# Routing weights of a mixture of experts repeated by DMA through DRAM in place of selection matmuls

### Which function is being tuned?

```python
x = x + tanh(g_xattn[0]) * xattn(layernorm(x), ctx_1024, Wq, Wk, Wv)
x = x + tanh(g_ffn[0]) * ffn(layernorm(x), w_gate, w1_e, w3_e, w2_e, w1_s, w3_s, w2_s)

def ffn(x, ...):                       # x: 1024 tokens of 128
    weights, idx = _gate(x, w_gate)    # sigmoid, two best groups, four best experts, normalised
    combine = (one_hot(idx, 16) * weights[..., None]).sum(1)      # token x expert
    g = silu(einsum('th,efh->tef', x, w1_e))
    u = einsum('th,efh->tef', x, w3_e)
    routed = einsum('tef,ehf,te->th', g * u, w2_e, combine)
    return routed + silu(x @ w1_s.T) * (x @ w3_s.T) @ w2_s.T
```

### What does the change do?

The copied weights go to a DRAM tensor `comb_rows` (16 rows of 1024). From there 16 DMAs a half, two for each routed step, bring each row back repeated over 64 partitions into `spread`, which lies in the space of the values of the first three batches. The selection matrix, its construction and the selection matmuls are gone, as is the split of the weights in two parts. The two PSUM banks that the repeated weights used become third buffers of h1 and h3, and silu is written over h1 in PSUM (for the shared steps and the last one into SBUF). VectorE now multiplies h3 by the weights first and by silu then. The routing of the first half stands earlier on VectorE, the logits and exponentials ahead of the first pair of the last batch; the routing of the second half ends one step earlier, and the product of step 8 no longer stands ahead of it. `turn_comb` is earlier in both halves and writes to another bank. GpSimd makes the low part of the weights in three pieces instead of one, and VectorE makes the high part of w2 earlier.

```diff
@@ -64,10 +64,13 @@
 SPLIT_RING = 4
+H_RING = 3
 LAG = 3
+W_PIECES = 3
 
...
 LOGITS3 = TURN_Y3 + 1
+COMB1 = 9
 WARM = (8, 2, 1)
@@ -135,8 +138,7 @@
         comb = sb("comb", [P, HTILES, P])
-        combT = sb("combT", [P, TOKENS], F32R)
-        sel = sb("sel", [P, EXPERTS * HIDDEN], F32R)
+        combT = sb("combT", [P, TOKENS])
         z_hi = sb("z_hi", [P, SPLIT_RING, BANK], F32R)
@@ -157,11 +159,15 @@
         early = probs[:, 0, :, :].rearrange("p a b -> p (a b)")
-        silu = [early[:, k * BANK:(k + 1) * BANK] for k in (0, 1)]
-        gated = [early[:, k * BANK:(k + 1) * BANK] for k in (2, 3)]
+        silu_shared = early[:, 0:BANK]
+        scaled = [early[:, k * BANK:(k + 1) * BANK] for k in (1, 2)]
         z = [early[:, k * BANK:(k + 1) * BANK] for k in (4, 5)] + [cT[:, 0, 0:BANK]]
         out_sb = xnT
-        sel_raw = xn[:, :, :].rearrange("p a b -> p (a b)")
+        routed_tiles = FT - 1
+        spread = cN[:, 0:BATCHES - 1, :].rearrange("p a b -> p (a b)")[:, 0:routed_tiles * BANK]
+        spread = spread.rearrange("p (t w) -> p t w", w=BANK)
+
+        comb_rows = nc.dram_tensor("comb_rows", (EXPERTS, TOKENS), F32).ap()
 
@@ -169,9 +175,8 @@
         ps_m = ps_x[:, 3, :]
-        h1 = [ps_s[:, 0, :], ps_s[:, 1, :]]
-        h3 = [ps_s[:, 2, :], ps_s[:, 3, :]]
-        spread = [ps_t[:, 0, :], ps_t[:, 1, :]]
+        h1 = [ps_s[:, 0, :], ps_s[:, 1, :], ps_t[:, 0, :]]
+        h3 = [ps_s[:, 2, :], ps_s[:, 3, :], ps_t[:, 1, :]]
         acc = [ps_o, ps_m]
@@ -181,11 +186,12 @@
         l_w = [sem(f"l_w{k}") for k in range(3)]
+        l_rows = sem("l_rows")
+        l_spread = [sem(f"l_spread{k}") for k in range(FT - 1)]
         s_fill = sem("s_fill")
...
         s_consts = sem("s_consts")
-        s_sel = sem("s_sel")
         s_tg = sem("s_tg")
@@ -231,9 +237,8 @@
         s_h3 = sem("s_h3")
-        s_spread = sem("s_spread")
         s_silu = sem("s_silu")
-        s_gated = sem("s_gated")
+        s_scaled = sem("s_scaled")
         s_z = sem("s_z")
@@ -298,6 +303,9 @@
             return slice(t * P, (t + 1) * P)
+
+        def silu_at(i):
+            return silu_shared if is_shared(i) or i == STEPS - 1 else h1[i % H_RING]
 
@@ -343,8 +351,26 @@
                         sp.dma_start(w_raw[:, k, :], w).then_inc(l_w[k], 16)
-            sp.wait_ge(s_wlo, 1)
+            sp.wait_ge(s_wlo, W_PIECES)
             sp.dma_start(w_raw[:, 0, :], w2T).then_inc(l_w[2], 16)
+            def spread_rows(h):
+                sp.wait_ge(s_combT_sb, h + 1)
+                if h == 0:
+                    sp.wait_ge(s_oT, BATCHES - 1)
+                cols = slice(h * HTOK, (h + 1) * HTOK)
+                sp.dma_start(comb_rows[:, cols], combT[0:EXPERTS, cols]).then_inc(l_rows, 16)
+                sp.wait_ge(l_rows, 16 * (h + 1))
+                for t in range(routed_tiles):
+                    if h >= 1:
+                        sp.wait_ge(s_z, FT * (h - 1) + t + 2)
+                    for n in range(2):
+                        e = 2 * t + n
+                        sp.dma_start(spread[n * HIDDEN:(n + 1) * HIDDEN, t, :],
+                                     comb_rows[e:e + 1, cols].broadcast_to([HIDDEN, HTOK])
+                                     ).then_inc(l_spread[t], 16)
+
+            spread_rows(0)
+            spread_rows(1)
             for n in range(PIECES * HALVES):
@@ -378,8 +404,10 @@
                 pool.wait_ge(s_whi, k + 1)
-                nc.gpsimd.tensor_tensor(w_lo[:, k, :], w_raw[:, k % 2, :], w_hi[:, k, :].bitcast(F32),
-                                        ALU.subtract).then_inc(s_wlo, 1)
+                w = WCOLS // W_PIECES
+                for m in (slice(n * w, (n + 1) * w) for n in range(W_PIECES)):
+                    nc.gpsimd.tensor_tensor(w_lo[:, k, m], w_raw[:, k % 2, m], w_hi[:, k, m].bitcast(F32),
+                                            ALU.subtract).then_inc(s_wlo, 1)
 
@@ -390,15 +418,6 @@
 
-            sel3 = sel_raw.rearrange("p (e f) -> p e f", f=HIDDEN)
-            pool.wait_ge(s_xT, NGROUP)
-            nc.gpsimd.memset(sel_raw, 0.0).then_inc(s_fill, 1)
-            pool.wait_ge(s_fill, 3)
-            nc.gpsimd.affine_select(out=sel3, in_=sel3, compare_op=ALU.not_equal, fill=1.0, base=0,
-                                    pattern=[[-1, EXPERTS], [0, HIDDEN]], channel_multiplier=1).then_inc(s_fill, 1)
-            pool.wait_ge(s_fill, 4)
-            nc.gpsimd.affine_select(out=sel3, in_=sel3, compare_op=ALU.not_equal, fill=1.0, base=-EXPERTS,
-                                    pattern=[[-1, EXPERTS], [0, HIDDEN]], channel_multiplier=1).then_inc(s_fill, 1)
             w_low(0)
@@ -503,10 +522,9 @@
                     act.wait_ge(s_turn, PAIRS * (BATCHES - 1))
-                if i >= 2:
-                    act.wait_ge(s_z, i - 1)
                 for m in pieces(i):
-                    nc.scalar.activation(silu[i % 2][:, m], h1[i % 2][:, m], ACT.Silu).then_inc(s_silu, 1)
+                    to = silu_at(i)
+                    nc.scalar.activation(to[:, m], h1[i % H_RING][:, m], ACT.Silu).then_inc(s_silu, 1)
 
@@ -516,7 +534,7 @@
                 act.wait_ge(s_combT, h + 1)
-                nc.scalar.copy(combT[:, h * HTOK:(h + 1) * HTOK], ps_t[:, 0, :]).then_inc(s_combT_sb, 1)
+                nc.scalar.copy(combT[:, h * HTOK:(h + 1) * HTOK], ps_m).then_inc(s_combT_sb, 1)
 
@@ -547,20 +565,20 @@
             first = PAIRS * (BATCHES - 1)
+            move_logits(1)
+            exp_logits(0)
             move_pair(first)
-            move_logits(1)
             move_pair(first + 1)
-            exp_logits(0)
             move_o(2)
...
             move_pair(first + 4)
+            move_comb(0)
             move_y(2)
             z_high(0)
+            move_o(3)
             move_logits(2)
-            move_o(3)
-            move_comb(0)
             for i in range(2, STEPS):
@@ -572,7 +590,7 @@
                     z_high(i - 1)
-                if i == FT:
+                if i == COMB1 - 1:
                     move_comb(1)
@@ -754,11 +772,8 @@
                         dve.wait_ge(s_combT, h)
-                    nc.vector.tensor_tensor(comb[:, :, 0:EXPERTS].bitcast(F32R), r_w[:], bc(r_winv[:], EXPERTS),
-                                            ALU.mult)
-                    route(nc.vector.tensor_tensor(r_w[:], r_w[:], bc(r_winv[:], EXPERTS), ALU.mult))
-                    nc.vector.tensor_tensor(comb[:, :, EXPERTS:2 * EXPERTS], r_w[:], comb[:, :, 0:EXPERTS],
-                                            ALU.subtract).then_inc(s_comb, 1)
+                    nc.vector.tensor_tensor(comb[:, :, 0:EXPERTS], r_w[:], bc(r_winv[:], EXPERTS),
+                                            ALU.mult).then_inc(s_comb, 1)
 
@@ -774,31 +789,41 @@
 
-            def gate(i):
-
+            def z_free(i):
                 if i >= Z_RING:
...
                     dve.wait_ge(s_zlo, done)
+
+            def gate_shared(i):
+
+                z_free(i)
                 dve.wait_ge(s_h3, i + 1)
+                dve.wait_ge(s_silu, i + 1)
+                nc.vector.tensor_tensor(z[i % Z_RING], silu_at(i), h3[i % H_RING], ALU.mult).then_inc(s_z, 1)
+
+            def combine(i):
+
+                h, t = i // FT, i % FT - 1
+                dve.wait_ge(s_h3, i + 1)
+                dve.wait_ge(l_spread[t], 32 * (h + 1))
+                if i >= 3:
+                    dve.wait_ge(s_z, i - 1)
+                for m in pieces(i):
+                    nc.vector.tensor_tensor(scaled[i % 2][:, m], h3[i % H_RING][:, m], spread[:, t, m],
+                                            ALU.mult).then_inc(s_scaled, 1)
+                z_free(i)
                 for n, m in enumerate(pieces(i)):
                     dve.wait_ge(s_silu, i + n + 1)
-                    if is_shared(i):
-                        nc.vector.tensor_tensor(z[i % Z_RING][:, m], silu[i % 2][:, m], h3[i % 2][:, m],
-                                                ALU.mult).then_inc(s_z, 1)
-                    else:
-                        nc.vector.tensor_tensor(gated[i % 2][:, m], silu[i % 2][:, m], h3[i % 2][:, m],
-                                                ALU.mult).then_inc(s_gated, 1)
-
-            def combine(i):
-
+                    dve.wait_ge(s_scaled, routed_steps(i) + n)
+                    nc.vector.tensor_tensor(z[i % Z_RING][:, m], silu_at(i)[:, m], scaled[i % 2][:, m],
+                                            ALU.mult).then_inc(s_z, 1)
+
+            def gate(i):
                 if is_shared(i):
-                    return
-                for n, m in enumerate(pieces(i)):
-                    dve.wait_ge(s_gated, routed_steps(i) + n)
-                    dve.wait_ge(s_spread, routed_steps(i))
-                    nc.vector.tensor_tensor(z[i % Z_RING][:, m], gated[i % 2][:, m], spread[i % 2][:, m],
-                                            ALU.mult).then_inc(s_z, 1)
+                    gate_shared(i)
+                else:
+                    combine(i)
 
```

(84 more changed lines are left out.)

### What did one profiled run look like?

How to read it: one execution, slowest core, us unless ns; L and a number is a source line. 1 busy time by engine, 2 the same in 40 slices (tenths; PEclk the granted TensorE clock), 3 DMA queues, 4 the chain that set the end, 5 groups by cost and what they waited for, 6 DMA issues and landing times.

```text
span 123.1 us, 1927 instructions
## 1 busy us (share of the span) xinstructions
PE 112.3 (91%) x584; PEld 94.7 (77%) x584; DVE 92.9 (75%) x259; ACT 65.7 (53%) x144; POOL 50.2 (41%) x45
## 2 busy tenths in 40 slices
PE   5989989979969999999999998969998969999990
PEld 5879968949959889798988887848875748888860
DVE  2678878808998639896799994898999958766442
ACT  4255997476359182747583335328954265644500
POOL 2241903199934806230250230182453547566400
PEclk9999999999999999999999999999999999999999
DMA  3997699950033000000000000000000000020002
GB/s 105 334 367 235 258 413 426 409 204 7 0 66 134 0 0 0 0 0 0 5 0 0 0 3 0 0 0 0 5 0 0 0 0 3 0 88 3 5 0 85
DMA packets 4067, 9.71 MB, mean 79 GB/s; under 512 B 852, under 2 KB 2520, under 8 KB 4056
## 3 DMA queue, kind: packets, MB, share of 16 engines
q1 hardware_dynamic: 3768, 9.45, 20.7%
q10 hardware_dynamic: 288, 0.13, 0.4%
HBM read 9.06 MB, written 0.52 MB: 78 GB/s over the span
## 4 chain that ended last, share of the span: by engine, by line
PE 37%; DVE 33%; DMA 11%; issue 7%; ACT 7%; POOL 2%; DVEq 1%; ACTq 0%
DMA cT<-in_ctxT 9%; PE ps_x L962 6%; PE ps_s L892 5%; PE ps_s L894 5%; PE ps_s L893 5%; DVE attn_scale L663 4%; DVE chunk_max L637 3%; PE ps_x L946 3%; DVE y L683 3%; DVE stats L599 2%; PE ps_x L1041 2%; DMA x_sb<-in_x 2%; PE ps_x L1062 2%; POOL rstd L366 2%; PE ps_x L1064 2%
## 5 line engine op out<-in xcount | busy, mean ns | idle before, releaser
L962 PE MATMUL ps_x<-pT,cN 128*128 128x256 f32 (+1 forms) x104 | 26.9, 381 | 0.2
L416 POOL TENSOR_TENSOR z_lo<-probs,z_hi 128x512 fp32r<-128x512 f32 x11 | 14.2, 1293 | 13.9 <-ACT z_hi L515 13.9
L962 PEld LDWEIGHTS ps_x<-pT,cN 128*128 128x128 f32 (+1 forms) x104 | 17.7, 190 | 2.0 <-issue 0.7
L452 ACT ACTIVATE probs<-ps_s,neg_max 128x800 f32<-128x800 f32 (+2 forms) x21 | 14.6, 705 | 4.1 <-DVE neg_max L643 3.9
L946 PE MATMUL ps_x<-ident,probs 128*128 128x128 f32 (+1 forms) x104 | 16.0, 274 | 0.5 <-ACT probs L452 0.5
L637 DVE TENSOR_REDUCE chunk_max<-ps_s 128x1 f32<-128x800 f32 (+2 forms) x21 | 14.3, 708 | 2.6 <-PE ps_s L894 2.4
L790 DVE TENSOR_TENSOR probs<-probs,ps_s 128x512 f32<-128x512 f32 (+1 forms) x17 | 11.0, 654 | 6.6 <-PE ps_s L894 4.7
L366 POOL TENSOR_TENSOR rstd<-vareps,neghalf 128x2 f32<-128x2 f32 (+1 forms) x7 | 6.3, 900 | 23.3 <-DVE vareps L605 23.3
L464 ACT COPY pT<-ps_x 128x512 f32<-128x512 f32 x16 | 9.4, 586 | 11.2 <-PE ps_x L946 11.1
L509 ACT ACTIVATE probs<-ps_s 128x512 f32<-128x512 f32 (+1 forms) x19 | 10.9, 579 | 8.3 <-PE ps_s L894 8.1
L892 PE MATMUL ps_s<-yT_hi,w_hi 128*128 128x512 f32 x36 | 14.8, 412 | 0.5 <-DVE probs L790 0.5
(11 more groups left out here) (128 smaller groups left out, 228.3 us busy)
## 6 DMA issues: line engine op xcount, KB each, us to landing
cN<-in_ctxN SPq DMA_DIRECT2D x4, 768.0 KB
cT<-in_ctxT SPq DMA_DIRECT2D x3, 800.5 KB, 11.0
w_raw<-in_w1T SPq DMA_DIRECT2D x1, 576.0 KB, 11.1
w_raw<-in_w3T SPq DMA_DIRECT2D x1, 576.0 KB, 12.0
w_raw<-in_w2T SPq DMA_DIRECT2D x1, 576.0 KB, 3.6
out_T<-xnT SPq DMA_DIRECT2D x4, 128.0 KB, 1.8
cT<-in_ctxT SPq DMA_DIRECT2D x1, 400.0 KB, 3.9
x_sb<-in_x SPq DMA_DIRECT2D x2, 128.0 KB, 3.0
```

Of the source, the lines that this page charges most:

```text
L416: nc.gpsimd.tensor_tensor(z_lo[:, k, :], z[i % Z_RING], z_hi[:, k, :].bitcast(F32), ALU.subtract).then_inc(s_zlo, 1)
L452: nc.scalar.activation(probs[:, b % 2, qt, a:e].rearrange("p (k w) -> p k w", k=banks), chunk_scores(s, c), ACT.Exp, bias=neg_max[:, s:s + 1],
L962: ins = nc.tensor.matmul(ps_o[:, 0:SEQ], cN[0:r, b, t * D:(t + 1) * D], pT[0:r, g % PT_RING, n * SEQ:(n + 1) * SEQ], start=(t == 0), stop= ...
```

### How fast was the old version?

| | before |
|---|---|
| time, median of 3 runs (lowest to highest) | 124.77 us (123.65 to 125.2) |
| span of the profiled execution | 123.1 us |
| TensorE matmul busy | 112.3 us (91%), 584 instructions |
| VectorE busy | 92.9 us (75%), 259 instructions |
| ScalarE busy | 65.7 us (53%), 144 instructions |
| GpSimd busy | 50.2 us (41%), 45 instructions |
| granted TensorE clock | 9 tenths or more in every slice of the span |
| chain that ended last, by engine | TensorE 37%, VectorE 33%, DMA 11%, issue 7%, ScalarE 7% |

### Faster or slower?

The edit saved 1.3% of the run time.

| | before | after |
|---|---|---|
| time, median of 20 runs (lowest to highest) | 124.45 us (123.19 to 125.31) | 123.25 us (121.71 to 125.17) |
| ratio to before, 95% interval | | 0.9865 (0.9837 to 0.9894) |
| span of the profiled execution | 123.1 us | 120.7 us |
| TensorE matmul busy | 112.3 us | 108.3 us |
| VectorE busy | 92.9 us | 85.9 us |

The changed kernel is 1.35% faster, 1.7 us by the ratio; the medians lie 1.2 us apart because in 8 of the 20 executions of the changed kernel the granted clock, averaged over the span, was 0.982 to 0.986, and the ratio leaves out most of those.

What follows compares the result with a forecast made beforehand. From about 78 us VectorE was taken to limit up to about 100 us, then TensorE; 1.85 + 0.3 + 1.2 - 1.0 = 2.35 us off 124.77 gave 122.4 us, 119.8 to 124.6 in 8 of 10 cases.

Steps and rivals of the forecast that it cites:

- The second half's matmuls: Eight routed steps where TensorE sets the pace: removing one 0.23 us matmul from each was to save 1.85 us.
- The first half's matmuls: Eight routed steps beside a saturated VectorE: their removed matmuls and the shorter routing tail were to save about 0.3 us.
- The smaller stop at the second half's routing: Around the second transpose of the weights, 92 to 119 us: 1.2 of TensorE's 1.65 us idle were to go.
- The round trip through DRAM: Weights' store, wait and broadcast, some 4 us: covered in the first half, delaying the tenth step's product, a 1.0 us loss.
- TensorE is full there, so nothing for it: At 60.9 us a tiny VectorE instruction of 2.46 us goes, but with TensorE full this was to save nothing.
- The strongest way to a slower time: Sixteen slower broadcasts: each routed step waits some 0.4 us, ending near 128 us; slower by over 2% given 0.13.

### Why the prediction came near, and which of its steps missed

**The main cause.** The kernel is 1.35% faster (ratio 0.9865, 0.9837 to 0.9894) because the selection matmuls have left TensorE; in the kernel before, those of the second half, where TensorE sets the pace, are the ones that count. With 13 of the 16 left out of the kernel before, and nothing else changed, the ratio was 0.9898 (0.9832 to 0.9965), and the stretch from the second half's transposed weights to the end shrank by 1.53 us, seven matmuls of 0.23 us. With 14 such matmuls put back into the changed kernel the gain was gone (0.9998, 0.9953 to 1.0043): in its trace 0.9 us of 1.5 us come behind the second half's rows, where five of the 14 stand, and 0.6 us because the rows came later. All other parts of the change together end near zero: they win and pay about the same. The traces show where they pay: TensorE of the changed kernel starts step 9 2.7 us sooner than before (92.21 us against 94.90), but takes 23.6 us from there to its last products against 23.4, as the wait for rows through DRAM takes back what eight matmuls gave. So the matmuls' gain is kept only because other parts, the earlier routing among them, pay for that wait. No run put back the matmuls of one half alone, so for the changed kernel the split between the halves is not shown.

**The second half's matmuls, 1.85 us for eight: right**, by that 1.53 us for seven.

**The first half's matmuls, almost nothing beside a full VectorE (0.3 us with the shorter routing tail): right for the matmuls.** With them alone left out, TensorE reached the second half's transposition no further ahead (0.82 us) than it had been before the first of them (0.79 us); from 78 to 92 us it rested 1.4 us longer instead.

**The smaller stop at the second half's routing, 1.2 us of the 1.65 us that TensorE rested: too large.** The 1.65 us were two waits, 0.54 us for a product and 1.11 us for the routing weights; in the changed kernel the two waits of these kinds take 0.62 and 0.70 us. So the stop shrank by some 0.3 us. The routing did end sooner, with three of VectorE's products behind it that formerly stood ahead: the transposition starts at 94.57 us instead of 99.64, with one step's up products and one down product still to come that formerly stood ahead of it. But TensorE, with less to do, came there sooner as well.

**The round trip through DRAM, minus 1.0 us, with the product of step 10 near 105 us: right in kind, small by half a microsecond.** That product ended at 104.14 us and TensorE waited 1.48 us for it. Store, wait and broadcast took 5.4 us, not some 4: a broadcast lands after 3.0 us in the median, where the estimate used the 1.8 us of the output's store, a transfer into DRAM. A nearer row, a load of the same 128 KB into SBUF, stood on the page of the kernel before:

```profile
x_sb<-in_x SPq DMA_DIRECT2D x2, 128.0 KB, 3.0
```

With the second half's transfers left out the ratio was 0.9766 (0.9649 to 0.9882, too wide for a size), and in its trace nothing took the wait's place. The earlier routing is spent here: with it one step later TensorE's wait grew to 3.1 us, and the ratio was 0.9985 (0.9942 to 1.0028), clock drops included.

**"TensorE is full there, so nothing for it", said of a 2.46 us instruction of VectorE at 60.9 us: wrong step.** This stall falls on an instruction of two elements per partition that starts while GpSimd is in one of 2.64 us. What the one at 60.9 us was worth no run tells, but it has a twin at 32.24 us, 2.58 us long, which stood on the path: row maxima, exponentials and the next scores wait behind it. In the changed kernel, with GpSimd's work in three pieces and the construction of the selection matrix gone from ahead of it, that one took 0.69 us, and TensorE was 1.4 us ahead at 36 us and 1.7 us at 56 us, 0.3 us of it from before. No run changed the pieces alone. The page "SBUF — State Buffer" of the Trainium skill says, in "Who interferes with whom", that VectorE in a two-port mode and GpSimd take one pair of ports as a lock for a whole instruction, the later one waiting. The trace agrees as far as it goes, as the two instructions ended at 34.82 and 34.80 us; in which mode VectorE's ran no run shows.

The normalisation of the last batch's tokens is another such instruction: 2.20 us before, 1.07 us in the changed kernel, and TensorE's wait for it fell from 1.21 to 0.62 us. With the 14 matmuls put back it took 2.17 us again. For the second batch's tokens it went the other way, 0.51 us before and 1.19 us in the changed kernel, ahead of the logits that TensorE then waits for. The change did not aim at either, and whether the two engines meet hangs on where both happen to start: the gain was luck.

**The order of the logits, not weighed at all: a missed step.** The change puts the logits of the second batch ahead of the first pair of the last one, where TensorE then waits 1.28 us for VectorE, and the lead of 1.7 us is 0.1 us afterwards. With this order alone undone the ratio was 0.9710 (0.9667 to 0.9753): the misplaced logits cost 1.9 us, more than the whole gain. A lead of 1.4 to 1.7 us and its loss were both left out of the sum, and they cancelled.

**The sum.** With 1.75 us for the eight matmuls, nothing for the first half, 0.3 us for the stop and minus 1.5 us for the round trip, the prediction's own terms come to some 0.6 us, an estimate from these traces, against 2.35 us predicted and 1.7 us measured. The rest came from what the sum did not hold, the shorter normalisation for one. That the number came out so near was in part luck.

**The strongest way to a slower time, broadcasts slower than a step: did not come.** Behind the first rows TensorE has no gap from 104.2 to 116 us.

**What stays open:** whether the third buffers alone are worth anything on top of hiding the rows, since with rings of two the kernel took 128.16 us or more but its clock fell as well; and what GpSimd's smaller pieces bring by themselves.

### What carries over to other kernels?

Removing a matmul pays only in the stretch where TensorE sets the pace, and there at its full price; in the other stretches the same edit gave nothing. If an operand comes through DRAM instead, cost store, wait and the landing of the nearest kind in your trace (here 3.0 us into SBUF, not 1.8 us into DRAM), and place its source that much earlier. When an edit moves an instruction in an in-order queue, ask at each new place whether its operand is ready when the queue gets there: here moving one pair of tiles back in front of the logits was worth 1.9 us, more than the whole change.

### What did the runs show of the hardware that was not expected?

TensorE's clock fell behind some of its waits of 1.3 to 3.1 us. With rings of two, TensorE waits 1.28 us up to 59.08 us, then works without a gap, and its granted clock is 0.51 from 61 to 63 us, the lower level of 1.2 GHz, so that transposes and products take nearly twice as long (four transposes 1.06 us, 0.60 us at the upper level); behind the wait of 2.7 us it is 0.50 from 96 to 100 us:

```profile
58.00:59.50 1.50, 0.42 (x4) 0.45 (x5) 0.89 (x4) 0.48 (x2) 0.00 (x0) 1.00 0.00 0
59.50:61.00 1.50, 1.50 (x12) 1.42 (x12) 0.46 (x2) 1.00 (x3) 0.00 (x0) 1.00 0.04 11
61.00:63.00 2.00, 2.00 (x9) 1.69 (x8) 1.83 (x10) 0.61 (x2) 0.00 (x0) 0.51 0.00 0
63.00:65.00 2.00, 2.00 (x8) 1.54 (x7) 0.57 (x5) 1.86 (x3) 0.00 (x0) 0.64 0.00 0
65.00:67.00 2.00, 2.00 (x16) 1.90 (x15) 1.26 (x8) 0.39 (x1) 0.00 (x0) 1.00 0.00 0
...
96.00:100.00 4.00, 3.48 (x9) 2.27 (x8) 2.90 (x6) 0.62 (x1) 1.29 (x2) 0.50 0.00 0
```

The same wait of 1.28 us in the profiled execution of the changed kernel left the clock at 1.00 throughout, so a wait of this length does not always bring the clock down. With the second half's routing later the granted clock was 0.51 from 60 to 62 us, behind that wait, and 0.50 from 108 to 109 us, behind one of 3.1 us. With the logits behind the first pair again, and the wait of 1.28 us gone, the clock averaged 0.996 or more in each of four executions, against 12 of 20 for the changed kernel; four are few, so that this wait was the reason is likely and not shown.
